# Source matmuls in full fp32 on 64 partitions each, a third product buffer, and the first sources of a tile ahead of its first wait

### Which function is being tuned?

```python
h = relu(layernorm(x))
# edges: messages from h[dst], weighted with edge_attr, summed by src
agg = segment_sum(msg, row, num_segments=n)
a0, a1 = agg[:, :64], agg[:, 64:].reshape(n, 32, 3)
xs, xv = h[:, :64], h[:, 64:].reshape(n, 32, 3)
u0 = einsum('nu,nv,uvw->nw', xs, a0, Wu_ss) * INV64 \
   + einsum('nui,nvi,uvw->nw', xv, a1, Wu_vv) * (INV_SQRT3 * INV32)
u1 = einsum('nu,nvi,uvw->nwi', xs, a1, Wu_sv) * INV_SQRT2048 \
   + einsum('nui,nv,uvw->nwi', xv, a0, Wu_vs) * INV_SQRT2048
u0 = u0 + xs @ Lu_s * INV8
u1 = u1 + einsum('nui,uw->nwi', xv, Lu_v) * INV_SQRT32
out = x + (h + concat(u0, u1))
```

### What was edited?

The sources take unsplit fp32 operands: "sv" reads h on partitions 0 to 63 and "vs" reads the sums on partitions 64 to 127, each as one full-precision matmul (two passes on TensorE) with weights of 64 rows; both are issued together when their two ring banks are free. All that made high and low parts goes: in the edge stage ht_high on ScalarE, ht_low on VectorE and two stores of a round; in the node stage the loads of h_parts, two ScalarE copies, GpSimd's split and the turn of hl on TensorE. lin_s becomes four full-precision matmuls of 32 columns. G has three buffers in place of two. s_b of k = 0 has two buffers of its own. A tile's first sources stand ahead of the wait for U0.

```diff
-            nc.scalar.activation(ht[u][:, :, :], tr[:, :, 0:T], ACT.Copy)
-            nc.scalar.activation(ht_high[u][:, :], tr[0:S, 0, 0:T], ACT.Copy).then_inc(ht_ready, 1)
+            nc.scalar.activation(ht[u][:, :, :], tr[:, :, 0:T], ACT.Copy).then_inc(ht_ready, 1)
...
-    G = [sb(f"G{r}", [128, JG, T]) for r in range(2)]
+    NB = 3
+    G = [sb(f"G{r}", [128, JG, T]) for r in range(NB)]
...
-    order_g = ["g", "g", "v", "g", "g", "s", "g", "v", "g", "g", "g", "v", "g", "g", "g", "v"]
+    order_g = ["g", "g", "v", "g", "g", "g", "v", "g", "g", "g", "v", "g", "g", "g", "v"]
...
-        def split(t):
-            pool.wait_ge(hi_ready, t + 1)
-            nc.gpsimd.tensor_tensor(hl[:, :, S:2 * S], A[:, :, 0:S], hl[:, :, 0:S].bitcast(F32),
-                                    ALU.subtract).then_inc(hl_ready, 1)
+        last_use = [max([m for m in range(g) if m % NB == g % NB], default=None) for g in range(NG)]
+        last_use = [max(m for m in range(NG) if m % NB == g % NB) - NG if m is None else m
+                    for g, m in enumerate(last_use)]
         def products(t, u, g):
...
-            if not (is0(t) and g < 2):
-                pool.wait_ge(taken_g, t * NG + g - 1)
+            if not (is0(t) and g < NB):
+                pool.wait_ge(taken_g, t * NG + last_use[g] + 1)
...
-        def source(t, u, n):
-            kind, k, c = chunks[n]
-            to = ring[n % NR][:, 0:T]
-            if not (is0(t) and n < NR):
-                pe.wait_ge(made, t * NCH + n - NR + 1)
-            frm, w = (h_parts, w_sv) if kind == "sv" else (parts, w_vs)
-            for half in range(2):
-                ins = nc.tensor.matmul(to, w[:, half, 128 * k:128 * k + 128], frm[u][:, :],
-                                       start=(half == 0), stop=(half == 1))
-            ins.then_inc(source_ready, 1)
+        def sources(t, u, n):
+            k = chunks[n][1]
+            pe.wait_ge(made, t * NCH + n - NR + 2)
+            for side, frm in enumerate((s_a[u][0:S, 0, :], s_b[u][S:2 * S, :])):
+                nc.tensor.matmul(ring[(n + side) % NR][:, 0:T], w_u[S * side:S * side + S, 128 * k:128 * k + 128], frm,
+                                 start=True, stop=True).then_inc(source_ready, 1)
...
-                for half in range(2):
-                    ins = nc.tensor.matmul(U0[:, 0:T], lin_s[:, half, :], h_parts[u][:, :],
-                                           start=(half == 0), stop=False)
+                for q in range(4):
+                    ins = nc.tensor.matmul(U0[V * q:V * q + V, 0:T], lin_s[:, V * q:V * q + V], s_a[u][:, 0, :],
+                                           start=True, stop=False)
...
         def body(t, u, last):
-            pe.wait_ge(parts_ready, t + 1)
-            pe.wait_ge(h_in[u], (t - u) * (H_LOADS // 2) + H_LOADS)
+            pe.wait_ge(h_ready, (t + 1) * COPIES)
+            pe.wait_ge(s_in[u], (t - u) * 16 + 32)
+            sources(t, u, 3)
             if not is0(t):
                 pe.wait_ge(u0_out, t)
             accumulate(0, u, None)
...
-                if n + 3 < NCH and chunks[n + 3][0] == "sv":
-                    source(t, u, n + 3)
-                    source(t, u, n + 4)
+                if 0 < n < NCH - 3 and chunks[n + 3][0] == "sv":
+                    sources(t, u, n + 3)
```

More of the change, by code:

```diff
@@ L38 @@
 JG = 2
-HL = 2 * S
 def program(nc, x, src, dst, attr, consts, weights, out):
@@ L73, in program @@
         ident = keep("ident", [128, 128])
-        ident_r = keep("ident_r", [128, 128], F32R)
         w_ss = keep("w_ss", [128, JS * KS, S])
         w_vv = keep("w_vv", [128, JV * KV, S])
-        w_sv = keep("w_sv", [128, 2, KW * 128], F32R)
-        w_vs = keep("w_vs", [128, 2, KW * 128], F32R)
+        w_u = keep("w_u", [128, KW * 128])
         sum_w = keep("sum_w", [128, KW, V])
-        lin_s = keep("lin_s", [128, 2, 128], F32R)
+        lin_s = keep("lin_s", [128, 128])
         lin_v = keep("lin_v", [128, V])
@@ L85, in program, with setup @@
             edge_w = ctx.enter_context(nc.sbuf_tensor("edge_w", [128, 544], F32))
[L86 to L89, removed]
+            prepared = setup(nc, ctx, agg, N, consts, weights, ident, edge_w, w_ss, w_vv, w_u, sum_w, lin_s, lin_v,
+                             back_s, back_v)
+            edges(nc, ctx, N, ET, x, x_t, src_col, src_row, dst_col, attr_t, consts, agg, hs, hv, ident, edge_w,
+                  prepared)
         with ExitStack() as ctx:
[L91 to L100, removed]
+            nodes(nc, ctx, NT, x_t, agg_t, out_t, hs_rows, hv_rows, bs, bv, ident, w_ss, w_vv, w_u, sum_w, lin_s,
+                  lin_v, back_s, back_v)
+def setup(nc, ctx, agg, N, consts, weights, ident, edge_w, w_ss, w_vv, w_u, sum_w, lin_s, lin_v, back_s, back_v):
     lin_s_eye = ctx.enter_context(nc.sbuf_tensor("lin_s_eye", [128, 128], F32))
@@ L107, in setup @@
     edge_scaled = ctx.enter_context(nc.semaphore("edge_weights_scaled"))
-    scaled = ctx.enter_context(nc.semaphore("weights_scaled"))
-    high = ctx.enter_context(nc.semaphore("weights_high"))
     edge_loads = [(ident[:, :], consts["ident"]), (edge_w[:, :], weights["edge_w"])]
     loads = [(w_ss[:, :, :], weights["w_ss"]), (w_vv[:, :, :], weights["w_vv"]),
-             (sv_raw[:, :], weights["w_sv"]), (vs_raw[:, :], weights["w_vs"]),
-             (sum_w[:, :, :], consts["sum_w"]),
-             (lin_raw[:, :], weights["lin_s"]), (lin_v[:, :], weights["lin_v"]),
+             (w_u[:, :], weights["w_u"]), (sum_w[:, :, :], consts["sum_w"]),
+             (lin_s[:, :], weights["lin_s"]), (lin_v[:, :], weights["lin_v"]),
              (lin_s_eye[:, :], consts["lin_s_eye"]), (lin_v_eye[:, :], consts["lin_v_eye"]),
              (back_s[:, :], consts["back_s"]), (back_v[:, :], consts["back_v"])]
-    splits = ((lin_raw, lin_s), (sv_raw, w_sv), (vs_raw, w_vs))
     cells = (N + T) * D
@@ L149, in scale_node_weights @@
         dve.wait_ge(loaded, 16 * len(loads))
-        dve.scalar_tensor_tensor(out=lin_raw[:, :], in0=lin_raw[:, :], scalar=INV8, in1=lin_s_eye[:, :],
-                                 op0=ALU.mult, op1=ALU.add).then_inc(scaled, 1)
+        dve.scalar_tensor_tensor(out=lin_s[:, :], in0=lin_s[:, :], scalar=INV8, in1=lin_s_eye[:, :],
+                                 op0=ALU.mult, op1=ALU.add)
         dve.scalar_tensor_tensor(out=lin_v[:, :], in0=lin_v[:, :], scalar=INV_SQRT32, in1=lin_v_eye[:, :],
@@ L155, in scale_node_weights @@
         dve.tensor_scalar(w_vv[:, :, :], w_vv[:, :, :], INV_SQRT3 * INV32, None, ALU.mult)
[L156 to L170, removed]
+        dve.tensor_scalar(w_u[:, :], w_u[:, :], INV_SQRT2048, None, ALU.mult)
     def edge_weights_ready(pe):
@@ L178, in setup @@
     return (load_edge_weights, load_node_weights, clear_some, pieces, scale_edge_weights, scale_node_weights,
-            high_weights, low_weights, edge_weights_ready, table_clear)
+            edge_weights_ready, table_clear)
 EDGE_FACTORS = [(0, 64, INV8), (64, 128, INV_SQRT32), (128, 192, INV8), (192, 256, INV_SQRT32),
@@ L187, with edges @@
 SV_AT = 128
-def edges(nc, ctx, N, ET, x, x_t, src_col, src_row, dst_col, attr_t, consts, agg, hs, hv, hp, ident, edge_w,
-          prepared):
+def edges(nc, ctx, N, ET, x, x_t, src_col, src_row, dst_col, attr_t, consts, agg, hs, hv, ident, edge_w, prepared):
     (load_edge_weights, load_node_weights, clear_some, pieces, scale_edge_weights, scale_node_weights,
-     high_weights, low_weights, edge_weights_ready, table_clear) = prepared
+     edge_weights_ready, table_clear) = prepared
     def sb(name, shape, dt=F32):
@@ L214, in edges @@
     ht = [sb(f"ht{u}", [128, 2, T]) for u in range(2)]
-    ht_high = [sb(f"ht_high{u}", [S, T], F32R) for u in range(2)]
-    ht_low = [sb(f"ht_low{u}", [S, T], F32R) for u in range(2)]
     GR = 2 * SUB
@@ L319, in store_turned @@
                 sp.dma_start(to, frm).then_inc(ht_stored[u], 16)
-            sp.wait_ge(low_ready, n + 1)
-            for to, frm in ((hp[n, 0:S, :], ht_high[u][:, :]), (hp[n, S:2 * S, :], ht_low[u][:, :])):
-                sp.dma_start(to, frm.bitcast(F32)).then_inc(ht_stored[u], 16)
         def load(n, u):
@@ L360, in _ @@
         for u in range(2):
-            sp.wait_ge(ht_stored[u], 16 * 7 * ET // 2)
+            sp.wait_ge(ht_stored[u], 16 * 5 * ET // 2)
     @block.gpsimd
@@ L460, in keys @@
             ins.then_inc(same_ready, 1)
[L462 to L466, removed]
         def count(n, u):
@@ L546, in body @@
                 keys(n - 1, 1 - u)
-                low(n - 1, 1 - u)
             if isinstance(n, int) and n == 1:
                 scale_node_weights(dve)
-            if isinstance(n, int) and n == 3:
-                low_weights(dve)
         rounds(dve, body)
@@ L587, in nodes_out @@
             if not under2(n):
-                act.wait_ge(ht_stored[u], (n - u) * 56)
-                act.wait_ge(low_ready, n - 1)
-            nc.scalar.activation(ht[u][:, :, :], tr[:, :, 0:T], ACT.Copy)
```

(127 more changed lines are left out.)

5 lines of the change are left out of this document (removed).

### What did one profiled run look like?

The page is one execution under the profiler, slowest core; times in us unless marked ns, Lnnn a source line. Parts: engine busy times, 40 slices in busy tenths (PEclk is TensorE's granted clock), DMA queues, the critical chain, the costliest instruction groups (busy, mean ns, idle before and its releaser), DMA issues.

```text
span 6605.9 us, 128864 instructions
## 1 busy us (share of the span) xinstructions
PE 5968.5 (90%) x40400; PEld 3052.3 (46%) x40400; DVE 5878.4 (89%) x9732; ACT 2823.3 (43%) x5005; POOL 5792.2 (88%) x2829
## 2 busy tenths in 40 slices
PE   3888888888689999999999999999999999999998
PEld 3888888888623333333333333333333333333333
DVE  4777777777589999999999999999999999999998
ACT  3555555555333434343434343433334343434343
POOL 4777777777689999999999999999999999999998
PEclk7999999999899999999999999999999999999999
DMA  7555555555476767767676767676767777676764
GB/s 269 113 109 109 110 109 111 110 108 110 87 174 163 163 163 162 164 161 166 158 168 158 169 157 166 162 164 163 162 162 163 163 162 164 161 166 159 168 158 114
DMA packets 552090, 994.99 MB, mean 151 GB/s; under 512 B 237052, under 2 KB 426092, under 8 KB 535804
## 3 DMA queue, kind: packets, MB, share of 16 engines
q1 hardware_dynamic: 349932, 895.81, 57.5%
q0 software_dynamic: 202000, 97.69, 8.9%
HBM read 771.78 MB, written 220.12 MB: 150 GB/s over the span
## 4 chain that ended last, share of the span: by engine, by line
POOL 47%; issue 23%; PE 1%; POOLq 1%; DMA 0%; SPq 0%; DVE 0%; ACT 0%; ACTq 0%; DVEq 0%
POOL G L977 32%; POOL VP L984 14%; POOL hl L967 1%; POOL VP L987 1%; POOLq L976 0%; PE U L1214 0%; DMA v_more<-sum_vectors 0%; PE U L1198 0%; PE ring L1171 0%; DMA A<-agg 0%; DMA sum_vectors<-st 0%; POOLq L983 0%; POOLq L986 0%; PE prep L1248 0%; POOLq L858 0%
## 5 line engine op out<-in xcount | busy, mean ns | idle before, releaser
L977 POOL TENSOR_TENSOR G<-s_a,s_b 128x1000 f32<-128x1000 f32 x1100 | 2548.2, 2344 | 297.1 <-PE U L1214 275.4
L1198 PE MATMUL U<-P,sum_w 128*32 128x500 f32 x9600 | 1579.0, 588 | 138.7 <-DVE P L1116 138.6
L1116 DVE TENSOR_TENSOR P<-ring,v_b 128x1500 f32<-128x1500 f32 x800 | 1370.3, 1713 | 143.5 <-PE ring L1171 142.6
L1116 DVE TENSOR_TENSOR VP<-ring,v_a 128x1000 f32<-128x1000 f32 x1200 | 1362.1, 1191 | 102.0 <-ACT ring L1051 61.3
L1116 DVE TENSOR_TENSOR P<-ring,v_a 128x1500 f32<-128x1500 f32 x800 | 1368.1, 1710 | 0.0
L1214 PE MATMUL U<-G,w_ss 128*32 128x500 f32 x8800 | 1204.1, 591 | 7.4 <-POOL G L977 1.3
L1236 PE MATMUL U<-VP,w_vv 128*32 128x500 f32 x2400 | 1193.9, 590 | 0.0
L1051 ACT ACTIVATE ring<-v_more 128x500 f32<-128x500 f32 x900 | 532.7, 592 | 1502.3 <-DVE P L1116 1492.1
L391 POOL DMA_INDIRECT agg<-total,to_i x400 | 818.0, 2045 | 271.8 <-DMA agg<-total,to_i 126.6
L987 POOL TENSOR_TENSOR VP<-VP 128x1000 f32<-128x1000 f32 x400 | 935.6, 2339 | 31.4
L984 POOL TENSOR_TENSOR VP<-VP 128x1000 f32<-128x1000 f32 x400 | 938.1, 2345 | 0.0
(11 more groups left out here) (95 smaller groups left out, 7525.1 us busy)
## 6 DMA issues: line engine op xcount, KB each, us to landing
v_more<-sum_vectors SPq DMA_DIRECT2D x400, 562.5 KB, 9.4
s_a<-h_scalars SPq DMA_DIRECT2D x100, 1000.0 KB, 10.0
s_b<-sum_scalars SPq DMA_DIRECT2D x800, 125.0 KB, 4.5
v_a<-h_vectors SPq DMA_DIRECT2D x200, 375.0 KB, 5.1
v_b<-sum_vectors SPq DMA_DIRECT2D x400, 187.5 KB, 5.3
sum_vectors<-st SPq DMA_DIRECT2D x600, 62.5 KB, 1.7
agg<-zeros POOLq DMA_DIRECT2D x25, 1262.5 KB, 40.8
xn<-x SPq DMA_DIRECT2D x100, 312.5 KB
```

What stands on the lines that cost most here:

```text
L977: nc.gpsimd.tensor_tensor(G[(u * NG + g) % 2][:, :, :], s_a[u][:, j0:j0 + JG, :], s_b[:, k, :].unsqueeze(1).broadcast_to((128, JG, T)), AL ...
L1116: nc.vector.tensor_tensor(out, ring[n % NR][:, 0:T].unsqueeze(1).broadcast_to((128, out.shape[1], T)), b, ALU.mult).then_inc(made, 1)
L1198: return nc.tensor.matmul(to, w, moving, start=start, stop=(at == stops[g] and end))
```

### How long did it take before?

| what | us |
|---|---|
| median of three runs | 6614.54 |
| lowest, highest | 6612.32, 6619.99 |
| the profiled execution's own time | 6607.67 |
| its span in the profile | 6605.9 |
| TensorE busy | 5968.5 (90%) |
| VectorE busy | 5878.4 (89%) |
| ScalarE busy | 2823.3 (43%) |
| GpSimd busy | 5792.2 (88%) |

### What happened to the run time?

Change in run time: -2.2%.

| what | before | after |
|---|---|---|
| median, us | 6613.43 (4 runs) | 6465.41 (4 runs) |
| lowest, highest | 6609.36, 6619.99 | 6463.02, 6471.93 |
| the profiled execution's own time | 6607.67 | 6471.93 |
| its span | 6605.9 | 6469.8 |

The ratio is 0.978, with a 95% interval of 0.9765 to 0.9794: 148 us less, against a forecast of 6465 us.

What follows compares the result with a forecast made beforehand. VectorE was taken as nearest to the floor in the node stage. From 6614.5 us, 130 (node stage), 15 (edge stage) and 5 (where stages meet) came off, 150 together, giving 6465 us, range 6400 to 6560.

Steps and rivals of the forecast that it cites:

- VectorE nearest to the floor, 1.3 us a tile to win: Node stage: VectorE, busy 45.7 of 47.5 us a tile, would lose 1.3 of its 1.85 us idle, 130 us in all.
- Most of that from the first sources leaving the queue behind U0's eviction: Node stage, tile start: first sources ahead of the wait for U0's eviction would clear most of VectorE's 1.44 us wait.
- the third buffer would give GpSimd slack: Node stage: a third G buffer and the missing 739 ns split would give GpSimd up to 3.5 us of slack.
- the two 64-row halves run together: Node stage, TensorE: two 64-row source matmuls would start together, so a pair costs about 0.9 us against 1.11.
- the gain of 1.5 us a tile for the source pairs: Node stage, TensorE: eight source pairs would save 1.5 us a tile, while lin_s would cost 0.3 more.
- TensorE then doesn't bind: Node stage: with cheaper source pairs and the turn of hl gone, TensorE would not limit the tile.
- The edge stage, 15 us less: Edge stage: without ht_low, ht_high and two stores, each of 100 rounds would save 0.15 us, 15 us in all.
- Where the stages meet, 5 us: Between edge stage and node stage: the change would save 5 us.
- The rival: Node stage: halves don't run together, 1.76 us a pair, TensorE binds, about 6800 us; chance of slower by over 0.2% 0.10.

### Why the forecast time was right, though several of its steps were not

**The main cause.** The change saves 148 us (6613.4 to 6465.4) because VectorE's idle time in the node stage falls from 1.86 to 0.46 us a tile, with its busy time at 45.5 to 45.7 us in either kernel. Two edits do it: TensorE makes a tile's first source operands (the matmuls whose results VectorE multiplies) ahead of its wait for ScalarE's eviction of the sum U0, and GpSimd's products G have a third buffer. Put into the old kernel alone they save 78 and 71 us; together they save 155 (6606.6 to 6451.9, ratio 0.9763 with an interval of 0.975 to 0.9776), while the sources stay split. All the rest, which is most of the diff (the sources in full precision, the work on high and low parts gone, the second buffer of s_b), brings no time that can be measured: 0.978 (0.9765 to 0.9794) with it, 0.9763 without.

**VectorE nearest to the floor, 1.3 us a tile to win: right.** The forecast took 1.3 of VectorE's idle time of 1.85 us a tile, 130 us. The idle time fell by 1.40 us, and the node stage by 150 us.

**Most of that from the first sources leaving the queue behind U0's eviction: half right.** The wait did go, 129.6 us in 90 tiles before and none after. But with this edit alone in the old kernel VectorE's idle time fell by only 0.88 us a tile: GpSimd still waited 1.9 us a tile for a G buffer, and waits of 0.4 us for a P and a VP buffer stood in VectorE's way. The forecast said that the third buffer would give GpSimd slack, but gave it no term of its own. With the third buffer alone VectorE's wait for the first sources was halved, 1.44 to 0.70 us, with their place unchanged, and TensorE's wait for GpSimd's last VP sum (46.5 us in 86 tiles before) was gone.

The two are restraints of one loop. GpSimd gets a G buffer back and works without a pause up to its last VP sum; TensorE takes that sum, and then come U0's eviction, lin_s (the linear term's matmul) and the first sources, of which the new order puts the sources first; VectorE waits for these; and further on in the tile TensorE hands back the next G buffer for which GpSimd waits. In the three kernels with two G buffers this loop is the tile. One turn of each in its trace, us:

| two G buffers | GpSimd, from its wait to TensorE's start on the last VP sum | from there to the end of GpSimd's next wait | the loop | a tile |
|---|---|---|---|---|
| before | 4043.29 to 4073.60: 30.31 | to 4090.85: 17.25 | 47.56 | 47.5 |
| before, first sources early | 4017.18 to 4047.49: 30.31 | to 4063.93: 16.44 | 46.75 | 46.7 |
| after, but two G buffers | 4003.13 to 4033.35: 30.22 | to 4050.49: 17.14 | 47.36 | 47.3 |

The new order shortens the second leg by 0.81 us. The third buffer frees GpSimd from waiting for that leg. GpSimd's split of 739 ns stood just ahead of its wait and inside the second leg, which TensorE and VectorE fill, so by these rows its going only made the wait longer.

**TensorE: the two 64-row halves run together, right; the gain of 1.5 us a tile for the source pairs, mis-sized.** The two halves start within 10 ns of each other (4018.40 and 4018.41 us). The Trainium skill has this in "TensorE: Matmul & The Clock Gate", section "The mechanism" and the table in "Why this matters for your kernels": matmuls in different row groups of the array run at once. The trace agrees. But the two passes are 0.52 us apart, not 0.44 as for the groups of 32 columns, so a pair takes 1.04 us where the split one took 1.11, and the forecast said 0.9: 0.6 us less a tile for eight pairs, in place of 1.5 (0.9 against 1.11 us would have made 1.7). lin_s takes 0.98 us where it took 0.54, 0.44 more and not 0.3. Beside the old kernel with both edits, the change takes 0.3 us a tile off TensorE's busy time (858.0 to 851.5 us in 900, 646 instructions of VectorE in each). None of this showed in the time, since TensorE didn't bind: "TensorE then doesn't bind" was right.

**What the form costs where TensorE stands in VectorE's way.** In the changed kernel each restraint, put back, costs more than it does with split sources: 117 us for the order and 128 for the buffer, where the old kernel with both edits loses 84 and 77 by dropping the same one (155 less 71, 155 less 78). With three buffers and the sources late, VectorE started 1.29 us after lin_s with split sources (4000.20 to 4001.49) and 2.22 us after it with full-precision ones (4021.96 to 4024.18), and its wait was 0.70 and 1.63 us: the same 0.93 us. lin_s gives 0.44 of it (0.98 against 0.54 us to the first source), and the rest is that the first source then needs two passes. With two buffers and the sources early, the second leg of the loop above is 0.70 us longer with full-precision sources, 17.14 against 16.44: 0.39 of it stands between TensorE's start on the VP sum and VectorE's start on the first source (2.22 against 1.83 us), and 0.21 in a later wait for a P buffer (0.60 against 0.39). GpSimd's wait is 3.34 us against 1.90, by this 0.70 and the split's 0.74.

**The edge stage, 15 us less: wrong.** It lost 662 ns of VectorE, a copy of 568 ns on ScalarE and two stores a round, and in its profile it ended 15.9 us later. With this work put back into the changed kernel the time was 6454.1 us (ratio 0.9762), not longer. In the profiles of eight kernels the first product comes at 1838.8, 1851.4, 1845.4, 1847.7 and 1842.5 us in the five kernels that make the high and low parts and at 1853.6, 1850.8 and 1855.9 us in the three that don't. VectorE is busy for 844 to 851 of the 1100 us from 600 to 1700 us in the five and for 798 to 800 in the three, so some 50 us of its work turned into idle time. Its statistics wait there for gathered rows, 121.1 us before and 146.7 after:

```profile
DVE stats L435 <- DMA xg<-x,dst_i: 121.1, 59, 5.9
```

```profile
DVE stats L401 <- DMA xg<-x,dst_i: 146.7, 47, 6.1
```

These two are far apart: over all eight profiles this wait is 115 to 132 us with the parts and 124 to 147 without. That gathers and scatters set the round is likely but not shown; TensorE is busy for 88% of that stretch before (972 of 1100 us), and the engines wait for one another too. Why the stage should be later still by about 8 us is open; the spread within the five is 12.6 us.

**Where the stages meet, 5 us: mis-sized.** It was 1.1 us (32.5 to 31.4). So the forecast of 6465 us met 6465.4 to the microsecond by luck: the node stage gave 20 us more than its term, and the other two terms, 20 us together, gave nothing that can be told from the edge stage's own spread.

**The rival**, two halves that don't run together, 6800 us, didn't come about: they start within 10 ns, and a pair takes 1.04 us and not 1.76.

### What carries over to other kernels?

Where three engines are each 93 to 96% busy, follow the loop between them and add up its legs: two waits of 1.4 us (VectorE) and 2.8 us (GpSimd) in the same tile were one loop of 47.56 us, and a buffer and a reordering each opened half of it. Independent matmuls that another engine waits for belong ahead of a wait for an eviction in TensorE's order. Work taken from an engine just ahead of its own wait saved nothing here, neither GpSimd's split nor VectorE's ht_low, and a change made of several edits has to be timed by its parts: most of this diff brought no time that could be measured.

### What did the runs show of the hardware that was not expected?

In the node stage after, at a granted clock of 1.00, two fp32 matmuls of 64 rows by 128 columns, 500 columns moving, in the two halves of the array start together, but their passes are 0.52 us apart (4018.40 to 4018.92, then 4019.44), against 0.42 us for the passes of four groups of 32 columns (4001.05 to 4001.47). Weight loads are 184 ns for the former and 108 ns for the latter; that these make the difference wasn't tested. The timeline of TensorE with the 32-column passes, then the weight loads of 2200 to 6400 us:

```profile
4001.05 0.60 PE L1101 MATMUL U<-P,sum_w 128*32 128x500 f32 x3
4001.07 0.58 PE L1139 MATMUL U<-VP,w_vv 128*32 128x500 f32 x1
4001.47 0.59 PE L1101 MATMUL U<-P,sum_w 128*32 128x500 f32 x3
```

```profile
L1101 PEld LDWEIGHTS U<-P,sum_w 128*32 128x32 f32 x8754 | 293.0, 108 | 1191.5 <-DVE P L1033 816.7 <-issue 365.6
...
L1077 PEld LDWEIGHTS ring<-s_a,w_u 64*128 64x128 f32 x1460 | 214.9, 184 | 594.7 <-DVE VP L1033 426.4 <-issue 93.8 <-DVE P L1033 74.5
```
